# Row scores from 64-row tiles, one maximum over both heads, and weight folds a step sooner

## The diff under test

The row scores are made from the high halves of the queries alone. Head 0's high half lies on partitions 0 to 63, head 1's on 64 to 127 (the low halves opposite), so each row-score matmul contracts 64 rows instead of 128, and the two heads' matmuls alternate. Both heads' row scores are made together, ahead of the turned scores of the step, after waits for the copied maxima of the step before and for the maximum. One VectorE instruction takes the maximum over both banks. The high halves are copied to q_hm by two DMAs instead of one. From pair 2 on the folds no longer use ps_s: they go into a PSUM bank of the turned scores that the exponentials have done with, after a wait for the step before's exponential; fold_n, fold_1, fold_2 and fold_3 come in steps 0, 1, 2 and 3, and M has two buffers.

```diff
+        def ps_i(g):
+            return ps_t[:, (g + 1) % 2, 0, :]
+        def ps_w(p, b):
+            return ps_f if p < 2 else ps_i(4 * (p - 2) + b)
+        def ps_n(p):
+            return ps_i(4 * p + 4 if p < NP - 1 else 4 * p + 2)
...
 # SyncE
-                sp.dma_start(q_hm[0:DC, b].bitcast(F32), q_hl[0:DC, b].bitcast(F32)).then_inc(qhm_in[b], 16)
+                for h in range(2):
+                    sp.dma_start(q_hm[0:DC, b, h].bitcast(F32),
+                                 q_hl[DC * h:DC * h + DC, b, h].bitcast(F32)).then_inc(qhm_in[b], 16)
...
 # ScalarE, between the two exponentials of a step
-                if b == 1:
-                    fold_n(p)
-                if b == 2 and is_at_most(p, NP - 3):
+                if b == 0 and p >= 1:
+                    fold_n(p - 1)
+                if b == 1 and is_at_most(p, NP - 3):
                     fold_g(p + 2)
+                if b == 2:
+                    if is_at_most(p, NP - 3):
+                        fold_mt(p + 2)
+                    elif p == NP - 1:
+                        fold_n(p)
                 if b == 3 and is_at_most(p, NP - 3):
-                    fold_mt(p + 2)
+                    fold_m(p + 2)
...
-                    elif b == 0 and is_at_most(p, NP - 2):
-                        fold_m(p + 1)
...
 # VectorE
-            def maxima(p, b, h, nth):
+            def maxima(p, b):
-                wait(v, s_done, 2 * (4 * p + b) + nth + 1)
-                nc.vector.tensor_reduce(mx[:, b, 2 * h:2 * h + 2], ps_s[:, h, :].rearrange("p (c l) -> p c l", c=SC),
+                wait(v, s_done, 4 * p + b + 1)
+                nc.vector.tensor_reduce(mx[:, b, :], ps_s[:].rearrange("p h (c l) -> p (h c) l", c=SC),
                                         AX_X, ALU.max).then_inc(max_set, 1)
...
 # TensorE
-            def scores(p, b, h):
+            def scores(p, b):
                 e = 4 * p + b
                 wait(pe, qlo_set, e + 1)
-                if h == 0:
-                    wait(pe, mxt_set, e)
-                else:
-                    wait(pe, max_set, 2 * e)
+                wait(pe, mxt_set, e)
+                wait(pe, max_set, e)
                 for c in range(SC):
-                    ins = mm(ps_s[:, h, S * c:S * c + S], q_hl[:, b, h, P * c:P * c + P],
-                             k_hi[:, b * S:(b + 1) * S], True, True)
+                    for h in range(2):
+                        half = slice(DC * h, DC * h + DC)
+                        ins = mm(ps_s[:, h, S * c:S * c + S], q_hl[half, b, h, P * c:P * c + P],
+                                 k_hi[half, b * S:(b + 1) * S], True, True)
...
-                    if looks_1 and rows_first(p, b):
+                    if looks_1:
                         turn_maxima(p1, b1)
                     if not opening and (is_at_most(p, NP - 2) or b + 3 < B):
-                        wait(pe, qlo_set, 4 * p + b + 3)
+                        wait(pe, qlo_set, g + 3)
                         queries(p + (b + 3) // B, (b + 3) % B)
-                    folds_3 = b == 0 and is_at_most(p, NP - 2)
-                    if folds_3 and not opening:
-                        wait(pe, max_set, 2 * (4 * p + 2))
-                        fold_3(p + 1)
-                    if looks_1 and not rows_first(p, b):
-                        turn_maxima(p1, b1)
-                    if looks_2 and not folds_3:
...
-                        scores(p2, b2, 1)
+                    if looks_2 and not opening:
+                        scores(p2, b2)
...
                         scores_t(p, b)
...
-                    if looks_2:
-                        scores(p2, b2, 0)
...
-                    if folds_3:
-                        wait(pe, mlo_set, p + 2)
-                        scores(p2, b2, 1)
-                    elif b == 1 or b > 1 and is_at_most(p, NP - 3):
-                        wait(pe, max_set, 2 * (4 * p + b + 2) + 1)
-                        (None, fold_n, fold_1, fold_2)[b](p if b == 1 else p + 2)
+                    elif b == 0:
+                        wait(pe, phi_set, g)
+                        fold_n(p - 1)
+                    elif is_at_most(p, NP - 3):
+                        wait(pe, phi_set, g)
+                        (None, fold_1, fold_2, fold_3)[b](p + 2)
...
                     if b >= 2:
                         values(p, b - 2)
```

More of the change, by code:

```diff
@@ L100, in flamingo_kernel @@
         mt_sb = sb("mt_sb", [P, DM])
-        m_hi = sb("m_hi", [P, IC, P], F32R)
-        m_lo = sb("m_lo", [P, IC, P], F32R)
+        m_hi = sb("m_hi", [P, 2, IC, P], F32R)
+        m_lo = sb("m_lo", [P, 2, IC, P], F32R)
         n_hi = sb("n_hi", [P, NP, DM], F32R)
@@ L212, in flamingo_kernel @@
         LN_GROUPS = (range(0, 2), range(2, 4), range(4, NT))
-        def rows_first(p, b):
-            return b != 1 and is_at_most(p, NP - 3 if b == 3 else NP - 2)
         block = ctx.enter_context(nc.Block())
@@ L279, in step @@
                         reload(wkr[:], w_kr[p + 2], f3_done, p + 2, wkr_in)
-                    if b == 1 and is_at_most(p, NP - 2):
-                        reload(wo[:], w_o[p + 1], nf_done, p + 1, wo_in)
+                    if b == 0 and p >= 1:
+                        reload(wo[:], w_o[p], nf_done, p, wo_in)
+                    if b == 1 and is_at_most(p, NP - 4):
+                        reload(f1w[:], w_f1[p + 3], f1_done, p + 3, f1w_in)
                     if b == 2 and is_at_most(p, NP - 4):
-                        reload(f1w[:], w_f1[p + 3], f1_done, p + 3, f1w_in)
-                    if b == 3 and is_at_most(p, NP - 4):
                         reload(wq[:], w_q[p + 3], f2_done, p + 3, wq_in)
@@ L331, in fold_g @@
                 wait(act, f1_done, p + 1)
-                nc.scalar.activation(g_sb[:], ps_f[:, 0:P], ACT.Copy).then_inc(g_set, 1)
+                nc.scalar.activation(g_sb[:], ps_w(p, 1)[:, 0:P], ACT.Copy).then_inc(g_set, 1)
             def fold_mt(p):
                 wait(act, f2_done, p + 1)
-                nc.scalar.activation(mt_sb[:], ps_f[:, 0:DM], ACT.Copy).then_inc(mtsb_set, 1)
+                nc.scalar.activation(mt_sb[:], ps_w(p, 2)[:, 0:DM], ACT.Copy).then_inc(mtsb_set, 1)
             def fold_m(p):
                 wait(act, f3_done, p + 1)
-                nc.scalar.activation(m_hi[:], ps_f[:, 0:DM].rearrange("p (c n) -> p c n", c=IC),
+                nc.scalar.activation(m_hi[:, p % 2], ps_w(p, 3)[:, 0:DM].rearrange("p (c n) -> p c n", c=IC),
                                      ACT.Copy).then_inc(mhi_set, 1)
@@ L344, in fold_n @@
                 wait(act, nf_done, p + 1)
-                nc.scalar.activation(n_hi[:, p, :], ps_f[:, 0:DM], ACT.Copy).then_inc(nhi_set, 1)
+                nc.scalar.activation(n_hi[:, p, :], ps_n(p)[:, 0:DM], ACT.Copy).then_inc(nhi_set, 1)
             def queries_high(p, b):
@@ L350, in queries_high @@
                 for h in range(2):
-                    ins = nc.scalar.activation(q_hl[0:DC, b, h, :],
+                    ins = nc.scalar.activation(q_hl[DC * h:DC * h + DC, b, h, :],
                                                ps_a[DC * h:DC * h + DC, 0:S], ACT.Copy)
@@ L501, in fold_m @@
                 wait(v, mhi_set, p + 1)
-                split_low(m_lo[:], ps_f[:, 0:DM].rearrange("p (c n) -> p c n", c=IC), m_hi[:].bitcast(F32), mlo_set)
+                split_low(m_lo[:, p % 2], ps_w(p, 3)[:, 0:DM].rearrange("p (c n) -> p c n", c=IC),
+                          m_hi[:, p % 2].bitcast(F32), mlo_set)
             def fold_n(p):
                 wait(v, nhi_set, p + 1)
-                split_low(n_lo[:, p, :], ps_f[:, 0:DM], n_hi[:, p, :].bitcast(F32), nlo_set)
+                split_low(n_lo[:, p, :], ps_n(p)[:, 0:DM], n_hi[:, p, :].bitcast(F32), nlo_set)
             nc.vector.memset(eps[:], EPS).then_inc(eps_set, 1)
@@ L543, in queries_low @@
                 for h in range(2):
-                    ins = nc.vector.tensor_tensor(q_hl[DC:P, b, h, :], ps_a[DC * h:DC * h + DC, 0:S],
-                                                  q_hl[0:DC, b, h, :].bitcast(F32), ALU.subtract)
+                    rows, others = slice(DC * h, DC * h + DC), slice(DC * (1 - h), DC * (1 - h) + DC)
+                    ins = nc.vector.tensor_tensor(q_hl[others, b, h, :], ps_a[rows, 0:S],
+                                                  q_hl[rows, b, h, :].bitcast(F32), ALU.subtract)
                 ins.then_inc(qlo_set, 1)
-            def maxima(p, b, h, nth):
-                wait(v, s_done, 2 * (4 * p + b) + nth + 1)
-                nc.vector.tensor_reduce(mx[:, b, 2 * h:2 * h + 2], ps_s[:, h, :].rearrange("p (c l) -> p c l", c=SC),
+            def maxima(p, b):
+                wait(v, s_done, 4 * p + b + 1)
+                nc.vector.tensor_reduce(mx[:, b, :], ps_s[:].rearrange("p h (c l) -> p (h c) l", c=SC),
                                         AX_X, ALU.max).then_inc(max_set, 1)
@@ L590, in _ @@
             keys_low(1)
-            maxima(0, 0, 0, 0)
-            maxima(0, 0, 1, 1)
```

(105 more changed lines are left out.)

## What the kernel has to compute

```python
# x: (4, 256, 256), ctx: (4, 256, 64); 16 heads, K=128, DC=64, DQ=192, R=64
h   = layernorm(x)
q   = (h @ Wq.T) -> heads;  q_big = q @ w_kc_q;  q_r = q_big @ W_qr
kv  = rope(ctx)                                   # (4, 256, 64)
k_r = kv @ W_kr                                   # per head
a   = softmax(q_r @ k_r.T)                        # per batch and head, 256 x 256
o   = ((a @ kv) @ w_kc_kv) -> concat heads @ Wo.T
x   = x + tanh(g_xattn) * o
x   = x + tanh(g_ffn) * (layernorm(x) @ (weight*scale).T + bias)
```

## Where the time went without the edit

| | |
|---|---|
| time, median of 3 runs | 189.89 us (186.79 to 192.26) |
| the profiled execution's own time | 186.31 us |
| its span | 184.3 us |
| TensorE busy | 170.6 us (93%) |
| VectorE busy | 135.4 us (73%) |
| ScalarE busy | 125.6 us (68%) |
| GpSimd busy | 79.0 us (43%) |
| granted TensorE clock, mean | 0.996 |

### Its profile

How to read it: one execution, slowest core, us unless ns; L and a number is a source line. 1 busy time by engine, 2 the same in 40 slices (tenths; PEclk the granted TensorE clock), 3 DMA queues, 4 the chain that set the end, 5 groups by cost and what they waited for, 6 DMA issues and landing times.

```text
span 184.3 us, 4628 instructions
## 1 busy us (share of the span) xinstructions
PE 170.6 (93%) x1768; PEld 148.1 (80%) x1768; DVE 135.4 (73%) x313; ACT 125.6 (68%) x241; POOL 79.0 (43%) x50
## 2 busy tenths in 40 slices
PE   0999987999999999999999999999999999999993
PEld 0677855977987888797798788878777999999992
DVE  4766978759777876976987687697874487777863
ACT  3359887887887889788788788978879633333410
POOL 0052004664456554466545656447649411111220
PEclk9999999999999999999999999999999999999998
DMA  5994323432552344243154231223100000000003
GB/s 170 362 278 137 99 63 79 115 92 49 126 145 51 100 111 114 52 138 93 43 134 119 81 100 42 48 41 93 44 17 4 0 0 28 32 28 30 4 0 114
DMA packets 10134, 15.56 MB, mean 84 GB/s; under 512 B 1537, under 2 KB 4865, under 8 KB 10113
## 3 DMA queue, kind: packets, MB, share of 16 engines
q1 hardware_dynamic: 10112, 15.28, 30.2%
HBM read 9.96 MB, written 1.05 MB: 60 GB/s over the span
## 4 chain that ended last, share of the span: by engine, by line
PE 66%; DVE 14%; ACT 8%; DMA 6%; issue 3%; SPq 0%; DVEq 0%; ACTq 0%
PE ps_a L712 16%; PE ps_t L712 15%; PE ps_s L712 15%; PE ps_c L712 14%; DVE mx L551 6%; DMA f1w<-w_f_dram 6%; DVE q_hl L544 5%; PE ps_s L789 3%; ACT q_hl L351 2%; DVE m_lo L498 2%; ACT m_hi L340 1%; PE ps_t L815 1%; PE ps_s L815 1%; ACT p_hi L408 1%; PE ps_t L956 1%
## 5 line engine op out<-in xcount | busy, mean ns | idle before, releaser
L316 POOL TENSOR_TENSOR p_lo<-p_f,p_hi 128x1024 f16<-128x1024 f32 x32 | 68.4, 2141 | 54.1 <-ACT p_hi L408 47.1
L551 DVE TENSOR_REDUCE mx<-ps_s 128x2 f32<-128x512 f32 x64 | 43.5, 690 | 8.7 <-PE ps_s L712 6.7
L393 ACT ACTIVATE p_f<-ps_t 128x1024 f32<-128x1024 f32 x32 | 32.7, 1023 | 8.8 <-PE ps_t L712 8.7
L408 ACT ACTIVATE p_hi<-ps_t 128x1024 f16<-128x1024 f32 x32 | 32.7, 1022 | 0.0
L544 DVE TENSOR_TENSOR q_hl<-ps_a,q_hl 64x256 fp32r<-64x256 f32 x64 | 27.1, 423 | 3.3 <-ACT q_hl L351 1.9
L712 PEld LDWEIGHTS ps_c<-v_hi,p_hi 128*128 128x128 f16 x256 | 23.6, 98 | 6.4 <-issue 3.6
L712 PE MATMUL ps_s<-k_hi,q_hl 128*128 128x256 f32 x128 | 26.9, 294 | 1.4 <-DVE m_lo L498 0.3
L351 ACT ACTIVATE q_hl<-ps_a 64x256 fp32r<-64x256 f32 x64 | 24.1, 376 | 5.9 <-PE ps_a L712 5.5
L712 PE MATMUL ps_c<-v_hi,p_hi 128*128 128x65 f16 x256 | 27.0, 196 | 0.2 <-DVE cx L561 0.2
L712 PE MATMUL ps_c<-v_lo,p_hi 128*128 128x64 f16 x256 | 26.7, 193 | 0.0
L712 PE MATMUL ps_c<-v_hi,p_lo 128*128 128x65 f16 x256 | 26.7, 193 | 0.0
(11 more groups left out here) (111 smaller groups left out, 361.6 us busy)
## 6 DMA issues: line engine op xcount, KB each, us to landing
q_hm<-q_hl SPq DMA_DIRECT2D x32, 128.0 KB, 2.3
wo<-w_o_dram SPq DMA_DIRECT2D x8, 320.0 KB, 3.0
f1w<-w_f_dram SPq DMA_DIRECT2D x8, 288.0 KB, 3.0
wq<-w_q_dram SPq DMA_DIRECT2D x8, 256.0 KB, 3.3
out_dram<-y SPq DMA_DIRECT2D x8, 128.0 KB, 1.7
kvr<-kv_rope_dram SPq DMA_DIRECT2D x1, 640.0 KB, 5.2
x_sb<-x_rows_dram SPq DMA_DIRECT2D x2, 256.0 KB, 3.5
wkr<-w_kr_dram SPq DMA_DIRECT2D x8, 64.0 KB, 2.0
```

The costliest lines, as they stand in the source:

```text
L316: nc.gpsimd.tensor_tensor(p_lo[:, b].rearrange("p j h s -> p (j h s)"), p_f32[:, b % 2, :], p_hi[:, b].rearrange("p j h s -> p (j h s)"), ...
L393: nc.scalar.activation(p_f32[:, b % 2, :], scores_t, ACT.Exp)
L408: nc.scalar.activation(p_hi[:, b].rearrange("p j h s -> p (j h s)"), scores_t, ACT.Exp).then_inc(phi_set, 1)
L551: nc.vector.tensor_reduce(mx[:, b, 2 * h:2 * h + 2], ps_s[:, h, :].rearrange("p (c l) -> p c l", c=SC), AX_X, ALU.max).then_inc(max_set, 1)
```

## Measured

Change in run time: +7.1%.

The changed kernel takes 200.12 us (median, 199.54 to 201.07) against 188.34 us before (186.12 to 192.26), a ratio of 1.071 with a 95% interval of 1.067 to 1.075. It is slower by 7%, above the forecast range of 187.5 to 198.5 us. The ratios leave out runs over 1.5% above the fastest of their kernel, so this one goes by 186.79 us for before.

What follows compares the result with a forecast made beforehand. TensorE set the pace before (15.43 us a pair); afterwards a loop through ScalarE would, at 15.7. Losses of about 1.6 us over six pairs and 1.4 in pair 6 took 189.89 to 192.8 us, range 187.5 to 198.5.

Steps and rivals of the forecast that it cites:

- the opening: Start of the kernel, before the regular pair steps: left as it is, with no change of time counted.
- the loop through ScalarE: Pair steps: copied maxima, row scores, turned scores, exponentials, next copy wait in a ring; 3.94 us a step, about 1.6 lost.
- TensorE's saving: Pair steps: less row-score work on TensorE, about 0.23 us a step if both heads' tiles run at once; eaten by the wait.
- Its length: ScalarE loop per step: 2.34 us to copy's end, 0.15 handover, 0.23 row scores, 0.08 tile switch, 1.14 to exponential; 3.94.
- the switch of tiles: TensorE, inside the ScalarE loop: changing to 64-row tiles adds an estimated 0.08 us to the row scores.
- the halving of the rows: Row scores on TensorE, 64-row tiles of two heads at once: 0.23 us in the loop, half of a step's 0.46.
- The steps without folds: Where no fold stands between exponentials: loop about 3.7 us against 3.21 before; about 1.4 us more over three steps of pair 6.
- The stall for fold_3: Pair steps: the detour of fold_3 and its copies goes away; no size given.
- The strongest way to clearly slower: Row-score tiles run one after the other: 0.46 us inside the loop, step about 4.17 us, time about 199 us; slower's chance 0.40.

## Looking back

### Why the prediction was wrong

The kernel became slower by 7%, 188.34 to 200.12 us by the medians and 13.4 us between the two profiled executions, where a loss of 3 us, 192.8 us (187.5 to 198.5) and "within 2%" had been given as likeliest. The main cause is the joining of the two heads' row scores ahead of the turned scores: with that undone (row scores and maxima in halves, over 128 rows, in the opening's old order, folds left in their new place) the kernel took 184.82 us, a little less than the 187.02 us of the kernel before beside it. Two steps of the prediction failed: it left the opening at no change, and that grew by 5.3 us; and it took the loop through ScalarE for 3.94 us a step, shortened by the 64-row tiles, where it is 4.11 us with them and 4.12 without.

- **The loop through ScalarE: right in kind.** The prediction said that the row scores now wait for the copy of the maxima, the turned scores stand behind them, and the copy stands behind both exponentials. The trace shows these links end to end in each step, and with row scores over 128 rows, moving two fold copies out of the loop, with all work kept, shortened just those steps, 4.00 and 4.12 us to 3.85 each. TensorE's saving was lost in it, as was said: going back to 128 rows left a pair at 16.37 us against 16.31.
- **Its length: the term that was mis-sized in the pairs.** Forecast was 3.94 us a step, measured are 4.11 (4.00 with the short copy). All the error lies between the copy's end and the next exponential, 1.77 us against 1.60: the row scores take 0.43 us up to the first turned-score matmul, where 0.31 had been taken (0.23 for half of the old rows and 0.08 for the switch of tiles), and from there it is 1.24 us to the exponential, not 1.14, as the first turned-score matmul is longer behind the switch too; the start behind the copy took 0.10 instead of 0.15. With 128 rows in the same place the two stretches were 0.55 and 1.14 us, in sum 0.02 us more. So the halving of the rows, put at 0.23 us less the switch, was worth next to nothing in the loop. A step is short, and 0.17 us in it is most of the margin over the 3.86 of before: 0.89 us a pair instead of 0.27, 4.4 us over pairs 1 to 5, where 1.6 had been forecast over six pairs.
- **The switch of tiles.** It was put at 0.08 us in all. The way out costs 0.10 us: the first turned-score matmul lasts 0.34 us up to the next, against 0.24 before. The way in costs 0.09: with the row scores behind the turned scores, where TensorE waits for nothing, it took 0.33 us with 64 rows and 0.24 with 128. In the loop the way in doesn't show, since the row scores start 0.10 us behind the copy with either. From the first row score to the second turned-score matmul it took 0.76 us with 64 rows and 0.78 with 128. So the tiles saved the loop about nothing. Behind the turned scores, where TensorE did not wait for them, a step with 64 rows took from 0.05 us less to 0.15 us more of TensorE's time, by the fold that came next, where the prediction counted on 0.23 less. The Trainium skill's page "TensorEngine Tiling (Array Packing)", section "Key Properties", says that a change of tiling mode drains TensorE; the trace agrees in that each change has its delay, 0.09 us at the way in and 0.10 at the way out.
- **The opening: left out, and the largest miss.** The prediction left it "as it is"; it grew by 5.3 us (g=0 to g=4, 18.1 to 23.4 us). Part is new waiting: the single maximum of 1.22 us starts when all four row-score matmuls are done, where before the first head's 0.69 us ran earlier; TensorE stood idle for 1.64 us behind one of them, where its longest such wait before was 0.96. The other part is the clock: TensorE had been busy for 0.63 of 2 us, and the granted clock went from 1.00 to 0.50, that is from 2.4 to 1.2 GHz, for about 10 us. With nothing changed but row scores over 128 rows, the clock stayed up in three of four runs and the opening took 20.6 us, which leaves about 2.5 us for the waiting and up to 2.8 for the clock; that kernel's one run with a lower clock was 2.0 to 2.5 us longer than its others. The Trainium skill's page "TensorE: Matmul & The Clock Gate", Part 1, says that the clock is gated by how busy the array has been; the trace agrees in that the fall follows the sparse stretch. Why one kernel keeps the clock and the next doesn't stays open: with the queries put ahead of the turned maxima once, the idle stretch was broken up and the clock fell all the same, 3 us later, though the kernel with 128 rows was busy for less of the same 4 us (2.90 against 3.10) and kept it.
- **The steps without folds: right in kind, undersized.** The loop was put at 3.7 us there, 1.4 us lost in pair 6. Measured are 3.84, 4.45 and 3.84 us: the 4.45 holds a copy of the linear layer's weights (0.72 us), which stands between the second exponential and the copy of the maxima, and so in the loop. The kernel before had the same copy in the same place, in a step of 3.36 us. Pairs 6 and 7 lost 3.0 us; with the row scores back in halves 1.1 of them stayed, part of it in a loop of 3.67 us a step over the maxima, their turning and the queries, which the change puts behind the turned maxima in every step. The prediction has neither that nor any loss in pair 7.
- **The stall for fold_3.** It was right that it goes: with the row scores and maxima back in halves, a pair takes 14.81 us, TensorE busy for 14.76, against 15.43 before. The prediction gave no number for it.
- **"The strongest way to clearly slower"**, 199 us, came near the time by luck. Its condition, tiles one after the other, is not what happened: the four 64-row matmuls take 0.50 us from first start to last end, against 0.63 to 0.72 for four of 128 rows. The loop came out almost as long (4.11 against 4.17 us) since the switch ate the gain, and the opening, which was in no sum, made up the rest.

Two other edits that took the row scores out of this loop did not help, and show how tight the step is. With the turned maxima in the values' bank the kernel took 203.6 us in its two faster runs: a loop through VectorE's context, of 4.32 us, took over. With the joint row scores behind the turned scores it took 198.79 us: a loop of 4.06 us over the one 1.24 us maximum, its turning, the queries and their halves took over, the same with 64 rows and with 128. So joining the heads closed a loop in each order tried. The kernel with both loops open had the row scores in halves and two half maxima around the queries' low halves; these came back together, so which of them is needed isn't shown, and neither is whether one maximum could be kept in another order.

### What to carry to other kernels

When engines run their lists in order and work several steps ahead, follow each new wait round until it comes back to its own instruction, and add up the loop for a step: engines at 60 to 90% busy say nothing of it. A loop of 4.1 us against a pace of 3.86 is within what two small estimates can hide, so take every link from a row, or widen the range by it; and a change that thins out the opening must be costed there as well, clock included. Two half-size steps with other work between them can beat one whole step that costs less in sum.

### What the runs showed of the hardware

Four matmuls of 64 rows, alternating between the two halves of the array, do run at the same time (0.50 us from first start to last end, against 0.63 to 0.72 for four of 128 rows). Yet the array needed 0.09 us more on the way in (0.33 against 0.24) and 0.10 more on the way out (0.34 against 0.24), and from the first row score to the second turned-score matmul it took in the loop as long with 64 rows as with 128, 0.76 against 0.78 us (0.70 with 128 rows in the opening, with no wait in front). A burst of four was too short to gain. One maximum over 1024 elements takes 1.22 us, two over 512 take 1.29 back to back, so joining them saves 0.07 us and delays the first half by 0.5. The granted clock can fall to half in the opening and cost 2 to 3 us; in the same kernel it stayed up in one run and fell in another (mean clock 1.000, 1.000, 1.000 and 0.971 with 128 rows and nothing else changed). In the eight runs of two other kernels with joint row scores over 128 rows (behind the turned scores, and with the fold copies moved) it lay between 0.973 and 0.991.
